# Order of masks and row scores, of VectorE's and GpSimd's work on a later batch, and of the first spreads, in the second attention of a two-layer block

### What is the reference?

```python
x = x + _L0_xattn_ref(_layernorm(x), ctx, ...)
x = x + _L0_ffn_ref(_layernorm(x), ...)
x = x + _L1_xattn_ref(_layernorm(x), ctx, ctx, mask, W_Q, W_K, W_V, W_O)
x = x + _L1_ffn_ref(_layernorm(x), ...)

def _L1_xattn_ref(Q, K, V, mask, W_Q, W_K, W_V, W_O):
    q = _split_heads(Q @ W_Q.T); k = _split_heads(K @ W_K.T); v = _split_heads(V @ W_V.T)
    scores = einsum('bhqd,bhkd->bhqk', q, k) / sqrt(DK)
    scores = where(mask == 0, -inf, scores)
    weights = nan_to_num(softmax(scores, axis=-1), nan=0.0)
    attn = einsum('bhqk,bhkd->bhqd', weights, v)
    return attn.transpose(0, 2, 1, 3).reshape(...) @ W_O.T
```

### What was edited?

The masks of the row scores are now the first product into banks 0 and 1 and the product of queries and keys the second; the waits for keys and queries move to the second. On VectorE the addition and the statistics of batch n + 3 go behind the second maximum, the normalising of batch n - 4 and the two small operations that write the negated maxima; the normalising too now comes behind the second maximum. On GpSimd, from step 0 on, the power for batch n + 3 goes behind the two gathers. On ScalarE the spreads of keys and values of batches 0 to 2 are done ahead of the first step.

```diff
@@ -583,7 +583,7 @@
                 if inside(b):
                     power1(b + 1, mvb[b % 2], pwb[b % 2], rsb[b % 2], "mv2", "pw2", "rr2")
                 b = n + 3
-                if inside(b):
+                if n < 0 and inside(b):
                     power1(b + 1, mva[b % 2], pwa[b % 2], rsa[b % 2], "mv", "pw", "rr")
                 b = n + 5
                 if inside(b):
@@ -594,6 +594,9 @@
                         pool.indirect_dma_start(out=yg[v][:, k, :], out_offset=None, in_=res_d[0],
                                                 in_offset=bass.IndirectOffsetOnAxis(ap=slot_i[:, k, b:b + 1], axis=0),
                                                 bounds_check=ROWS - 1, oob_is_err=False).then_inc(C[f"g{v}"], 16)
+                b = n + 3
+                if n >= 0 and inside(b):
+                    power1(b + 1, mva[b % 2], pwa[b % 2], rsa[b % 2], "mv", "pw", "rr")
                 b = n + 2
                 if inside(b) and b >= TURNS:
                     masks(b)
@@ -883,6 +886,14 @@
 
             experts_act(0)
 
+            def spread_values(b):
+                return act.activation(blocks(vx[b % 4], 0, M, DK), vs[:, b, :].rearrange("p (g j d) -> p g j d", g=HG, j=HG), ACT.Identity)
+
+            def spread_keys(b):
+                for j in range(HG):
+                    last = act.activation(kb[b % TURNS][:, j, :], kT[:, b, :], ACT.Identity, scale=band[:, j:j + 1])
+                last.then_inc(C["kb"], 1)
+
             def exponentials(b, half):
 
                 if inside(b):
@@ -908,12 +919,12 @@
                 b = n + 1
                 if inside(b):
                     act.wait_ge(C["qv"], b + 1)
-                    act.activation(qT[b % TURNS][:, :], bank[4][:, QU], ACT.Identity)
-                    act.activation(blocks(vx[b % 4], 0, M, DK), vs[:, b, :].rearrange("p (g j d) -> p g j d", g=HG, j=HG),
-                                   ACT.Identity).then_inc(C["qve"], 1)
-                    for j in range(HG):
-                        last = act.activation(kb[b % TURNS][:, j, :], kT[:, b, :], ACT.Identity, scale=band[:, j:j + 1])
-                    last.then_inc(C["kb"], 1)
+                    last = act.activation(qT[b % TURNS][:, :], bank[4][:, QU], ACT.Identity)
+                    if b >= TURNS:
+                        last = spread_values(b)
+                    last.then_inc(C["qve"], 1)
+                    if b >= TURNS:
+                        spread_keys(b)
                 exponentials(n - 1, 0)
                 if n == 22:
                     router_exp(LAYER1, *CALLS1[0])
@@ -923,6 +934,9 @@
             act.wait_ge(Z["pre"], 10)
             act.wait_ge(setup_m, 5)
             act.wait_ge(K["turned"], len(units))
+            for b in range(TURNS):
+                spread_values(b)
+                spread_keys(b)
             for n in STEPS:
                 step(n)
             router_exp(LAYER1 + 2, *CALLS1[2])
@@ -1259,20 +1273,21 @@
                 groups = (2 * half, 2 * half + 1)
                 if first:
                     if half == 0:
+                        pe.wait_ge(C["mb"], b + 1)
+                    if 2 * b + half > 0:
+
+                        pe.wait_ge(C["mx"], 2 * b + half)
+                    for g in groups:
+                        pe.matmul(bank[g % 2][:, 0:HG * M].rearrange("p (j g t) -> p j g t", j=HG, g=HG), ident_bf[:, :],
+                                  nmh[b % 4][:, 0, :, 2:32].unsqueeze(1).to_broadcast([128, HG, HG, 30]),
+                                  start=True, stop=False)
+                else:
+                    if half == 0:
                         pe.wait_ge(C["kb"], b + 1)
                         pe.wait_ge(C["qve"], b + 1)
-                        pe.wait_ge(C["mb"], b + 1)
-                    if 2 * b + half > 0:
-
-                        pe.wait_ge(C["mx"], 2 * b + half)
                     for g in groups:
                         rows = slice(32 * g, 32 * g + 32)
-                        pe.matmul(bank[g % 2][:, 0:HG * M], qT[b % TURNS][rows, :], kb[b % TURNS][rows, :, :].rearrange("p j m -> p (j m)"),
-                                  start=True, stop=False)
-                else:
-                    for g in groups:
-                        last = pe.matmul(bank[g % 2][:, 0:HG * M].rearrange("p (j g t) -> p j g t", j=HG, g=HG), ident_bf[:, :],
-                                         nmh[b % 4][:, 0, :, 2:32].unsqueeze(1).to_broadcast([128, HG, HG, 30]),
+                        last = pe.matmul(bank[g % 2][:, 0:HG * M], qT[b % TURNS][rows, :], kb[b % TURNS][rows, :, :].rearrange("p j m -> p (j m)"),
                                          start=False, stop=True)
                     last.then_inc(C["s"], 1)
 
@@ -1298,11 +1313,12 @@
             def round_of(n, half):
 
                 bt = n - 1 if half else n - 2
-                for first in (True, False):
-                    if inside(n):
-                        scores(n, half, first)
-                    if inside(bt):
-                        turned(bt, 1 - half, first)
+                if inside(n):
+                    scores(n, half, True)
+                    scores(n, half, False)
+                if inside(bt):
+                    turned(bt, 1 - half, True)
+                    turned(bt, 1 - half, False)
 
             def step(n):
                 round_of(n, 0)
@@ -1892,6 +1908,20 @@
                     dve.wait_ge(C["x3"], b4 + 1)
                     settle(dve.bn_stats(stb[b4 % 2][:, :], xs[:, b4, :]))
                     dve.bn_aggr(mvb[b4 % 2][:, :], stb[b4 % 2][:, :]).then_inc(C["mv2"], 1)
+                maxima(n, 1)
+                if inside(b4):
+                    dve.wait_ge(C["mv2"], b4 + 1)
+                    dve.wait_ge(C["rr2"], b4 + 1)
+                    dve.tensor_scalar(hs[:, b4, :], xs[:, b4, :], mvb[b4 % 2][:, 0:1], rsb[b4 % 2][:, :],
+                                      ALU.subtract, ALU.mult).then_inc(C["ln2"], 1)
+                if inside(n):
+                    top = mxa[n % 2][:, :].rearrange("p (g j) -> p g j", g=HG)
+                    put = nmh[n % 4][:, :, :, :].rearrange("p j g t -> p g j t")
+                    dve.wait_ge(C["mx"], 2 * n + 2)
+
+                    settle(dve.tensor_scalar(put[:, :, :, 0], top, -BIG / 10, -1.0, ALU.max, ALU.mult))
+                    dve.scalar_tensor_tensor(out=put[:, :, :, 1], in0=top, scalar=-BIG / 10, in1=put[:, :, :, 0],
+                                             op0=ALU.max, op1=ALU.add).then_inc(C["nm"], 1)
                 b = n + 3
                 if inside(b):
                     dve.wait_ge(C[f"g{b % TURNS}"], 32 * (b // TURNS + 1))
@@ -1900,20 +1930,6 @@
                     dve.wait_ge(C["x2"], b + 1)
                     settle(dve.bn_stats(sta[b % 2][:, :], xs[:, b, :]))
                     dve.bn_aggr(mva[b % 2][:, :], sta[b % 2][:, :]).then_inc(C["mv"], 1)
-                if inside(b4):
-                    dve.wait_ge(C["mv2"], b4 + 1)
-                    dve.wait_ge(C["rr2"], b4 + 1)
-                    dve.tensor_scalar(hs[:, b4, :], xs[:, b4, :], mvb[b4 % 2][:, 0:1], rsb[b4 % 2][:, :],
-                                      ALU.subtract, ALU.mult).then_inc(C["ln2"], 1)
-                maxima(n, 1)
-                if inside(n):
-                    top = mxa[n % 2][:, :].rearrange("p (g j) -> p g j", g=HG)
-                    put = nmh[n % 4][:, :, :, :].rearrange("p j g t -> p g j t")
-                    dve.wait_ge(C["mx"], 2 * n + 2)
-
-                    settle(dve.tensor_scalar(put[:, :, :, 0], top, -BIG / 10, -1.0, ALU.max, ALU.mult))
-                    dve.scalar_tensor_tensor(out=put[:, :, :, 1], in0=top, scalar=-BIG / 10, in1=put[:, :, :, 0],
-                                             op0=ALU.max, op1=ALU.add).then_inc(C["nm"], 1)
                 if n == 21:
                     late[0].first(C["lgev"], CALLS1[0][1])
                 elif n == 23:
```

More of the change, by code:

```diff
@@ L1261, in scores @@
                     if half == 0:
-                        pe.wait_ge(C["kb"], b + 1)
-                        pe.wait_ge(C["qve"], b + 1)
                         pe.wait_ge(C["mb"], b + 1)
@@ L1268, in scores @@
                     for g in groups:
-                        rows = slice(32 * g, 32 * g + 32)
-                        pe.matmul(bank[g % 2][:, 0:HG * M], qT[b % TURNS][rows, :], kb[b % TURNS][rows, :, :].rearrange("p j m -> p (j m)"),
+                        pe.matmul(bank[g % 2][:, 0:HG * M].rearrange("p (j g t) -> p j g t", j=HG, g=HG), ident_bf[:, :],
+                                  nmh[b % 4][:, 0, :, 2:32].unsqueeze(1).to_broadcast([128, HG, HG, 30]),
                                   start=True, stop=False)
                 else:
+                    if half == 0:
+                        pe.wait_ge(C["kb"], b + 1)
+                        pe.wait_ge(C["qve"], b + 1)
                     for g in groups:
```

(4 more changed lines are left out.)

### Where does the old version spend its time?

One profiled execution on the slowest core, in us unless ns is written; L12 is line 12 of the kernel. 1 busy time (PEld: TensorE's weight loads), 2 busy tenths in 40 slices (PEclk: granted clock), 3 DMA queues, 4 the chain that ended last, 5 costly groups with the idle time before them and its releaser, 6 DMA issues.

```text
span 806.5 us, 15778 instructions
## 1 busy us (share of the span) xinstructions
PE 705.3 (87%) x5556; PEld 518.3 (64%) x5556; DVE 503.3 (62%) x1529; ACT 402.5 (50%) x1105; POOL 409.7 (51%) x566
## 2 busy tenths in 40 slices
PE   5899998899888766499956999999999995799998
PEld 3666566565555454288843677777777773678887
DVE  4666779879887883022215578777788876823322
ACT  3778765656665313133313566666666652222232
POOL 6412123311287466800015677777777534699930
PEclk9999999999999857699985999999999997689999
DMA  9200500000011000225411111100000000214544
GB/s 196 52 13 25 195 1 1 0 2 1 5 41 39 23 20 7 60 74 146 117 50 33 27 27 28 29 20 17 12 13 12 6 2 1 78 55 122 133 104 110
DMA packets 58474, 38.21 MB, mean 47 GB/s; under 512 B 9194, under 2 KB 53924, under 8 KB 58404
## 3 DMA queue, kind: packets, MB, share of 16 engines
q1 hardware_dynamic: 52996, 31.60, 14.6%
q0 software_dynamic: 4096, 5.28, 2.4%
q10 hardware_dynamic: 1312, 0.43, 0.3%
HBM read 26.25 MB, written 14.16 MB: 50 GB/s over the span
## 4 chain that ended last, share of the span: by engine, by line
PE 63%; DVE 18%; ACT 9%; issue 4%; POOL 3%; DMA 2%; ACTq 0%; POOLq 0%; DVEq 0%
PE ps L1220 9%; PE ps L1229 9%; PE ps L1291 5%; PE ps L1270 5%; PE ps L1274 4%; PE ps L1372 3%; ACT hT L727 3%; PE ps L1295 3%; DVE mxa L1845 2%; PE ps L1047 2%; PE ps L1032 2%; PE ps L1084 2%; PE ps L1426 2%; POOL rows L505 1%; PE ps L1067 1%
## 5 line engine op out<-in xcount | busy, mean ns | idle before, releaser
L594 POOL DMA_INDIRECT yg<-res,slot_i x64 | 67.7, 1057 | 91.8 <-DMA res<-ye 75.5
L1845 DVE TENSOR_REDUCE mxa<-ps 128x8 f32<-128x960 f32 x64 | 73.7, 1152 | 43.1 <-PE ps L1274 42.9
L890 ACT ACTIVATE pT<-ps 120x1024 f32<-120x1024 f32 x64 | 65.5, 1023 | 68.1 <-PE ps L1295 68.1
L1229 PEld LDWEIGHTS ps<-w,hT 128*128 128x128 f32 x640 | 76.5, 192 | 5.1
L505 POOL DMA_INDIRECT rows<-hs,slot_i x64 | 66.1, 1033 | 22.2 <-issue 17.8
L1270 PE MATMUL ps<-kb,qT 32*128 32x480 f32 x256 | 72.3, 640 | 4.9 <-DVE mxa L1845 4.6
L1229 PE MATMUL ps<-w,hT 128*128 128x128 f32 x640 | 76.6, 275 | 0.0
L1291 PE MATMUL ps<-qT,kb 32*120 32x128 f32 x1024 | 73.6, 282 | 0.8 <-ACT nmr L907 0.8
L1291 PEld LDWEIGHTS ps<-qT,kb 32*120 32x120 f32 x1024 | 61.0, 180 | 9.1 <-ACT nmr L907 8.6
L611 POOL TENSOR_SCALAR nmh<-mk 128x480 bf16<-128x480 int32 x32 | 58.6, 1830 | 2.4
L1823 DVE TENSOR_SCALAR hT<-ps 128x320 f32<-128x320 f32 x32 | 15.7, 492 | 62.1 <-PE ps L1220 62.1
(11 more groups left out here) (270 smaller groups left out, 1838.0 us busy)
## 6 DMA issues: line engine op xcount, KB each, us to landing
res<-ye SPq DMA_DIRECT2D x16, 320.0 KB, 2.9
w<-in_L_ffn_W_dram SPq DMA_DIRECT2D x16, 256.0 KB, 3.7
c_s<-in_ctx_dram SPq DMA_DIRECT2D x12, 240.0 KB, 3.3
rows<-ye SPq DMA_DIRECT2D x8, 320.0 KB, 4.4
rowbuf<-rows SPq DMA_DIRECT2D x8, 320.0 KB, 3.9
yb<-res SPq DMA_DIRECT2D x8, 320.0 KB
xs<-in_x_dram SPq DMA_DIRECT2D x8, 256.0 KB, 7.1
w<-L_ffn_experts_inter_dram SPq DMA_DIRECT2D x8, 256.0 KB, 3.4
```

The lines of the kernel that those rows point to most:

```text
L594: pool.indirect_dma_start(out=yg[v][:, k, :], out_offset=None, in_=res_d[0], in_offset=bass.IndirectOffsetOnAxis(ap=slot_i[:, k, b:b + 1], ...
L890: act.activation(pT[b % 2][0:M, 2 * half:2 * half + 2, :], ps[0:M, 2:4, :], ACT.Exp).then_inc(C["p"], 1)
L1229: last = pe.matmul(bank[6 + r // 4][:, (r % 4) * D:(r % 4 + 1) * D], hT[s][:, c, r * 128:(r + 1) * 128], w2[s][:, c, :], start=(c == 0 and ...
L1845: dve.tensor_reduce(mxa[b % 2][:, 8 * half:8 * half + 8].rearrange("p (g j) -> p g j", g=2), ps[:, 0:2, 0:HG * M].rearrange("p g (j m) -> ...
```

### What were the times without the change?

| | |
|---|---|
| time before, median of 3 | 807.77 us (807.68 to 809.83) |
| profiled execution | 808.31 us, span 806.5 us |
| busy in the span | PE 705.3, PEld 518.3, DVE 503.3, ACT 402.5, POOL 409.7 us |
| busy from 480 to 660 us | PE 178.58, PEld 133.20, DVE 144.00, ACT 118.53, POOL 128.93 us; granted clock 1.00 |
| waits for longest, 440 to 660 us | ACT pT for PE 62.2 us; DVE mxa for PE 39.6 us; POOL pwb for DVE 29.1 us |

### What was predicted before the run?

TensorE was taken to set the pace in the second attention, partly waiting inside a round; 12 us from about 29 steps plus 1 us at the start, about 13 us in total, gave 795.5 us, range 790.5 to 802 us.

### Faster or slower?

Run time went down by 1.1%.

| | before | after |
|---|---|---|
| time, median | 808.62 us (807.68 to 809.83) | 799.15 us (799.01 to 799.9) |
| ratio | | 0.9891, 95% interval 0.9872 to 0.991 |
| profiled execution | 808.31 us, 806.5 us span | 799.22 us, 797.4 us span |

The account below looks back on a forecast made before the run.

Parts of the forecast that it names:

- the wait for nmr: Second attention, second round: transposed scores wait until ScalarE has written nmr, losing 0.55 us in every step.
- The 0.42 us a step: Second attention, TensorE: masks of roughly 0.42 us run while nmr is written; 0.4 us expected back per step.
- the shorter hand-over at the end of the step: Next row scores no longer stand right behind VectorE's second maximum; adds at most 0.1 us.
- The 29 steps: Second attention: about 29 steps have the same form, 29 x 0.42 = 12 us.
- the moved work fits into VectorE's idle time: VectorE in a step: the moved 1.3 us of work fits in the idle time ahead of the first maximum.
- the steps with routing: Second attention, steps where VectorE also routes: may give less; no size given.
- VectorE's part: VectorE's second maximum, at 538.62 to 539.77 before, moves up by over 0.5 us; adds at most 0.1 us.
- The early spread: Start of second attention: spreading keys (1.24 us) and values leaves the path to the first scores; 1 us more.
- The way to a slower kernel: GpSimd's power behind two gathers and VectorE's later work delay normalised rows; TensorE waits 0.3 us more per step: 817 us; slower 0.04.

### Why was the prediction right, and where its sum was off?

**The main cause.** In the second round of a step TensorE's transposed scores need nmr, the negated maxima and masks that ScalarE was still writing. Before, the products of that round took 1.63 us where the first round's took 1.08; with the masks ahead of them TensorE has work meanwhile, and they take 1.21. VectorE's earlier second maximum lets the step shrink with that: both together make a step 6.86 us long instead of 7.24, and the second attention 237.60 us instead of 247.29. Either alone leaves the steps at 7.24 us (masks first alone) or 7.19 (VectorE's and GpSimd's new order alone). That the second round is what counts on TensorE was shown by going back to the old order in the first round alone: steps of 6.82 us, 797.62 us in all. Which of the pieces of work that moved on VectorE matters most was not tried apart.

**The forecast.** 795.5 us, within 790.5 to 802; measured 799.15. The direction, and the wait for nmr that the forecast named as the cause, were right; but about 13 us were forecast and 9.5 came, and one part of the change, VectorE's, was given too small a role.

**The 0.42 us a step.** The forecast reckoned that the masks' 0.42 us would fill most of a wait of 0.55. The wait shrank by just that (0.55 to 0.13 us), but the match to the hundredth is luck: the masks now take 0.50 us, and nmr is done 0.59 us behind the start of the round instead of 0.50. The step gained 0.38, because the new order also moves hand-overs on TensorE: by the starts of its groups the masks take 0.50 us in either round instead of 0.42 and 0.41, the products that add nmr 0.48 instead of 0.43, while the pieces ahead of the masks got shorter, the last transpose by 0.13 us (0.30 to 0.17) and the queries by 0.09 (0.40 to 0.31). The forecast took the shorter hand-over at the end of the step for a gain of its own, at most 0.1 us; the longer masks and adds (0.27 us together) used up both. The Trainium skill, in "TensorE: Matmul & The Clock Gate", under "The mechanism" of its part on row and column tiling, says that weight loads overlap running products only where the row groups differ. The trace agrees only in part: behind the masks, which fill all rows, the weight loads of the row scores, on 32 rows, stand idle for 0.40 us in every round; but the two weight loads of the masks (537.09 to 537.30) run on beside the first product of the masks (from 537.20), on the same rows. What holds the loads back for the 0.40 us is therefore not shown.

**The 29 steps.** The forecast counted 29 steps of equal gain. This term was the most mis-sized. 17 plain steps (4 to 21) gave 6.31 us, 0.37 each. The ten steps from 21 to 31, most of them with routing, gave 2.32 us, 0.23 each, since the routing now stands with the moved work ahead of the next first maximum: one such step takes 8.20 us, 7.58 before. That the moved work fits into VectorE's idle time ahead of that maximum held in the plain steps only, where VectorE still waits 0.54 us there. The forecast named the steps with routing without pricing them.

**VectorE's part.** The forecast counted VectorE's earlier second maximum as a small gain beside the other, at most 0.1 us a step. It is a condition of the whole: VectorE's and GpSimd's new order alone is worth nothing (807.95 us, ratio 0.9997), yet without it the masks first leave the steps at 7.24 us, shown twice, without and with the early spread. VectorE then works 4.33 us from the first maximum to the second without a pause, and with 1.15 us for that maximum, 0.14 to the masks and 1.62 to the next first maximum it goes round in 7.24 us. TensorE was the busier engine, but two rings of nearly the same length lay on each other, and only shortening both shortens the step.

**The early spread.** The forecast expected 1 us from taking the spread of the first keys and values off the way to the first scores. 0.03 us came up to the first maximum, and with the spreads put back into the steps the kernel took 799.34 us. What failed here was to read the spread as the last thing ahead of the first scores: the transpose of the second batch stood ahead of them in TensorE's queue, waiting for VectorE in either kernel.

**The way to a slower kernel.** GpSimd's power behind two gathers was feared to delay the normalised rows. It is the reverse: with that power back ahead of the gathers the steps took 8.32 us and the kernel 831.64 us in one execution, since the late statistics then hold up gathers, masks and the other power.

**The sum of the traces.** 9.69 us less in the second attention, 1.03 less ahead of it, 1.62 more behind it make the 9.1 us of the spans. The last two are in code that did not change; that they nearly cancel is luck. The same cut through the trace of every kernel (us; the last column is how long the granted clock fell to 0.50 a second time behind the attention):

| kernel | ahead | second attention | behind | second fall |
|---|---|---|---|---|
| before | 414.9 | 247.3 | 144.3 | 6.8 |
| changed | 413.9 | 237.6 | 145.9 | 10.2 |
| masks first alone | 412.9 | 246.8 | 141.7 | none |
| VectorE's and GpSimd's order alone | 414.5 | 247.8 | 143.6 | 3.4 |
| changed, without the early spread | 414.8 | 237.7 | 145.9 | 10.2 |
| changed, old order on TensorE in the first round | 412.1 | 236.6 | 146.3 | 10.2 |
| changed, without VectorE's and GpSimd's order | 412.7 | 245.8 | 141.5 | none |
| changed, power ahead of the gathers | 412.5 | 271.9 | 145.5 | 10.2 |

The attention itself is short wherever both parts of the change are in and GpSimd's power stands behind the gathers, and only there. The rest moves the totals by up to 6 us: masks first alone came out at 801.33 us with the attention only 0.5 us shorter. The second fall seems to go with the order of the work: none in either kernel with masks first but VectorE's order of before, and in those two the clock averaged over the whole execution was 0.936 or more in 12 of 14 executions, in the kernel before in 3 of the 27 measured beside them. What in that order decides it stays open. The difference ahead of the attention arises in the first 20 us, where all eight do the same: one early pair of products (cT and mT, about 14 us in) took 1.94 us in the four kernels with 413.9 us or more ahead and 1.04 in the other four, and the first products of snT and g_s then start at 19.3 to 20.0 us against 17.6 to 17.9. Why is open too.

### What carries over to other kernels?

Where an engine in order stands before a product that waits, look for work behind it that does not wait and put it in front; here the masks, bf16, covered most of a 0.55 us gap. Before pricing such a gap by itself, follow the other engine's ring through the same buffers: if it is as long as the step, half of a change brings the steps nothing, and both halves together all. Judge part changes by the length of the stage in the trace, not by the total alone, when parts that did not change can move by 2 us or more.

### What did the runs show of the hardware that was not expected?

The total of a kernel of 800 us moved by some 2 to 6 us at places that no edit touched, in part where the granted clock changed between 1.00 and 0.50 (2.4 and 1.2 GHz). In 12 us that begin 40 us behind the attention TensorE was busy for 9.3 to 9.4 us in the kernel before, in the changed one and in the one with masks first alone, but at 0.72, 0.57 and 1.00 it got through 39, 27 and 55 products. Shortly before or at the start of this stretch TensorE had waited for VectorE's selections (1.18 us before, 1.68 after, 0.86 with masks first alone), which looks as if the longer wait brought the longer fall. The other traces do not bear that out: in the changed kernel without VectorE's and GpSimd's order the wait was 1.62 us and the clock stayed at 1.00, and with that order alone it was 1.69 us and the clock fell for 3.4 us only.
